# V's blocks below the diagonal in pairs of columns, row by row; 14 products of layer two in halves

## The chip, the cores and the metric

One Trainium2 chip, all 8 cores. Every core works on one batch element alone and runs the same program; no core talks to another. The metric is the time of one execution on the device, in microseconds (us), of the slowest of the 8 cores: the median of the runs. Before the change it is 120.4 us (3 runs, 119.81 to 120.43).

## The reference, cut to what matters

Two graph layers over the same adjacency matrix `adj` (per batch element 2048 x 2048), each followed by a residual and a layer norm:

```python
def L0(x, W, U, w_scale):                 # W is adj
    Ws = 0.5 * (W + W.T)
    K = Ws * sigmoid(U @ U.T)
    d = rsqrt(max(K.sum(-1), 1e-12))
    return w_scale * (K * d[:, None] * d[None, :]) @ x

def L1(nodes, edges):                     # edges is adj
    A = edges + eye(N)
    return (A @ nodes) / A.sum(-1, keepdims=True)

x = layernorm(x + L0(x, adj, U, w_scale))
x = layernorm(x + L1(x, adj))
```

x is 2048 x 64 for each batch element; all numbers are float32.

## The kernel before, in words

The host hands each core V, the transpose of its `adj`, cut into 16 x 16 blocks of 128 x 128. The whole of V (16 MiB) is loaded once and stays in SBUF in `v_sb`. A block has 128 partitions and 512 bytes in each; four block rows or block columns are a chunk, and a quad is the 4 x 4 blocks of two chunks. `block_at(r, q)` says where block (r, q) lies in `v_sb`, and the host packs V in DRAM in the order in which the loads take it.

**Loads.** The block rows are taken in groups: row 0, row 1, then two rows at a time. A tile is one group with one chunk of columns on or right of the diagonal. It has a row part (the group's rows, in that chunk) and a column part (the blocks below the diagonal that mirror them). `runs_of` cuts a part into runs of blocks that lie side by side in `v_sb`, and runs of one size that follow each other are put into one load with a count. All 45 loads of V go out on SyncE's queue (L937), in the order of the tiles, with the loads of x (L946) and of two row stretches of `adj` itself (L943) among them. Each tile has one semaphore, and whoever reads a tile waits for all of its loads (L536's strips, L755's sums).

In a quad below the diagonal the blocks lie column by column, four blocks a column (`at = b * G + a`); in a quad on the diagonal rows 0 and 1 lie row by row, and rows 2 and 3 column by column, two blocks a column. So the column part of a group of two rows comes as one load of two runs: two runs of 2048 bytes in each partition (512 KB, nine loads), or two runs of 1024 bytes where the part has half the rows (256 KB, seven loads). The row part of such a group is one run of 4096 bytes.

**Layer one.** For each strip (one block row, one chunk) PE transposes V's mirror blocks (`pe_strip`, L536), DVE adds them to V's rows (`dve_s`, L755), PE and ACT make the gate (L545, L644), DVE multiplies (`dve_k`, L767) into K, PE turns K's blocks for the other side (L571, L564), POOL makes z = d * x (L884, L889), and PE adds up the products K z in PSUM (`pe_product`, L553). The order of work is written out by hand for each engine (`PE_ORDER`, `ACT_ORDER`, `DVE_ORDER`, `POOL_ORDER`), and an engine never leaves it: a strip whose tile is late holds up all that stands behind it on PE.

**Layer two** runs straight on V (`pe_layer2`, L594): for each of the 16 block rows m, x1 of that block is the stationary operand and V's row the moving one. The columns come in four pieces: `PIECES = [(0, 0, G), (1, 0, 2), (1, 2, 3), (1, 3, G)]`, so piece 0 has 512 columns of chunk 0 and of chunk 1, piece 1 has 256 columns of chunks 2 and 3, pieces 2 and 3 have 128 of each. The two chunks of a piece (h = 0, 1) go to the two column halves of the array and run side by side:

```python
for h in range(2):
    c = 2 * pair + h
    mm = pe.matmul(y2_bank[n][C * h:C * (h + 1), 0:(q1 - q0) * P], z1[:, place(m), 0:C],
                   v_row(m, c * G + q0, c * G + q1), ...
                   tile_position=(0, C * h))
```

A step `layer<m>.<n>` in PE's order is such a pair of products. A float32 matmul shows as two MATMUL and two LDWEIGHTS instructions in the trace, so a step is four of each. `v_row` reads a row of a quad: one stretch where its blocks lie side by side, else blocks at a fixed step. Behind each piece ACT copies the sum out (L678), PE turns it back (L604), DVE makes the mean, residual and layer norm (L827 to L854) with POOL's reciprocal root (L909), and SyncE or ACT stores it (L953, L683).

Of the kernel before, what the change touches and what calls it, by code (L numbers as in the profile page):

```python
# [12 lines left out]
P = 128  # L13
N, C, R = 2048, 64, 16
NB = N // P
G = 4
CW = G * P
NC_ = NB // G
# [16 lines left out]
def group_of(m):  # L35
    return next(g for g, (first, end) in enumerate(GROUPS) if first <= m < end)


def chunk_of(m):
    return m // G  # L40
# [15 lines left out]
def place(m):  # L56


    return (chunk_of(m) // 2 * G + m % G) * 2 + chunk_of(m) % 2
# [22 lines left out]

def block_at(r, q):

    i, j, a, b = chunk_of(r), chunk_of(q), r % G, q % G
    if i < j or i == j and a < 2:
        at = a * G + b
    elif i > j:  # L90
        at = b * G + a
    else:
        at = 2 * G + b * 2 + a - 2
    return ((i * NC_ + j) * G * G + at) * P


def block_step(r, c):

    return block_at(r, c * G + 1) - block_at(r, c * G)


def runs_of(first, end, c0, c1):

    if block_step(first, c0 // CW) == P and block_step(end - 1, c0 // CW) == P:
        return [(first, end, c0, c1)]
    if first % G < 2 and block_step(first, c0 // CW) == P:
        return [(first, 2, c0, c1)] + runs_of(2, end, c0, c1)
    return [(first, end, at, at + P) for at in range(c0, c1, P)]


PARTS = []
# [2 lines left out]
for _t in TILES:  # L114
    for _part in (row_part(*_t), col_part(*_t)):
        if _part[1] <= _part[0]:
            continue
        for _run in runs_of(*_part):
            _b0, _b1, _c0, _c1 = _run
            _size = (_b1 - _b0) * (_c1 - _c0)  # L120
            if LOADS and LOADS[-1][0] == _t and LOADS[-1][2] == _size and LOADS[-1][1] + LOADS[-1][3] * _size == block_at(_b0, _c0 // P):
                LOADS[-1][3] += 1
            else:
                LOADS.append([_t, block_at(_b0, _c0 // P), _size, 1, _at])
            PARTS.append((_t, _run, _at))
            _at += P * _size
# [16 lines left out]
def strip_first(m, c):  # L143

    return max(m, c * G)


def strip_width(m, c):
    return ((c + 1) * G - strip_first(m, c)) * P
# [10 lines left out]
def turned_no(s):  # L160

    return TURNED_STRIPS.index(s)
# [157 lines left out]
def build(nc, x, v_in, w_in, u, w_scale, out):  # L320
    with ExitStack() as ctx:  # L321
        def sb(name, shape, dt=F32):
            return ctx.enter_context(nc.sbuf_tensor(name, shape, dt))
# [7 lines left out]
        v_sb = sb("v_sb", [P, NB * N])  # L331
# [21 lines left out]
        z1 = u_both[:, 0:NB * Z1 * 2].bitcast(F32).rearrange("p (n c) -> p n c", c=Z1)  # L353
        x1 = z1[:, :, 1:Z1]
        y2_bank = [acc[:, 0, :], acc[:, 1, :], banks[:, 2, :], banks[:, 4, :]]
# [77 lines left out]

        def v_row(m, q0, q1):

            at, step = block_at(m, q0), block_step(m, chunk_of(q0))
            if step == P:
                return v_sb[:, at:at + (q1 - q0) * P]
            quad_end = (chunk_of(m) * NC_ + chunk_of(q0) + 1) * G * CW
            columns = v_sb[:, quad_end - (G - q0 % G) * step:quad_end]  # L440
            return columns.rearrange("p (q m) -> p q m", m=step)[:, 0:q1 - q0, (at - quad_end) % step:(at - quad_end) % step + P]

        def strip(m, c):

            row = quad_rows(chunk_of(m), c)[:, m % G, :]
            return row[:, CW - strip_width(m, c):]
# [44 lines left out]
        def pe_wait(pe, semaphore, value):  # L491

            if passed.get(semaphore.name, 0) < value:
                passed[semaphore.name] = value
                pe.wait_ge(semaphore, value)

        def bank_of(*u):
            return banks[:, BANK[u], :]
# [86 lines left out]
        def pe_layer2(pe, m, n):  # L585
            pair, q0, q1 = PIECES[n]
            pe_wait(pe, x1_ready, m // LN1_BLOCKS + 1)
            if m == 0:
                pe_wait(pe, diag_added, NB)
                pe_wait(pe, ones_placed, 1)  # L590
                pe_wait(pe, y_out, 2 * pair + 2)
            for h in range(2):
                c = 2 * pair + h
                mm = pe.matmul(y2_bank[n][C * h:C * (h + 1), 0:(q1 - q0) * P], z1[:, place(m), 0:C],  # L594
                               v_row(m, c * G + q0, c * G + q1),
                               start=(m == 0), stop=True, skip_group_check=True, tile_position=(0, C * h))
            if m == NB - 1:
                mm.then_inc(piece_done, 1)

# [8 lines left out]
        def pe_program(pe):  # L608

            pe.wait_ge(ident_made, 2)  # L610
            pe.wait_ge(const_made, 2)
            for _ in range(WARM_UP):
                pe.matmul(acc[0:32, 0, 0:P], ones[:, :], ident[:, :], start=True, stop=True,
                          skip_group_check=True, tile_position=(0, 0))
            for kind, what in PE_STEPS:
                if kind == "strip":
                    pe_strip(pe, *what)
                elif kind == "gate":
                    pe_gate(pe, *what)
                elif kind == "prod":  # L620
                    pe_product(pe, *what)
                elif kind == "y":
                    pe_y_turned(pe, *what)
                elif kind == "layer":
                    pe_layer2(pe, *what)
                elif kind == "out":
                    pe_y2_turned(pe, *what)
                elif kind in ("move", "stat"):
                    pe_split(pe, kind, *what)
                else:  # L630
                    pe_turn(pe, (kind, what))
# [110 lines left out]
        def dve_s(v, s):  # L742
            m, c = STRIPS[s]
            first, width = strip_first(m, c), strip_width(m, c)
            v.wait_ge(tile_in[(group_of(m), c)], TILE_NEEDS[(group_of(m), c)])
            if s in LOADED_STRIPS:
                v.wait_ge(rows_in[(group_of(m), c)], 16)
                out = other = strip(m, c)
            else:
                v.wait_ge(wt_ready, turned_no(s) + 1)  # L750
                out = other = bank_of("strip", (s,))[:, 0:width]
            rows = v_row(m, first, (c + 1) * G)
            if len(rows.shape) == 3:
                out, other = (ap.rearrange("p (q m) -> p q m", m=P) for ap in (out, other))
            v.tensor_tensor(out, rows, other, ALU.add).then_inc(s_ready, 1)  # L755

        def dve_k(v, s):
# [99 lines left out]
        def dve_program(v):  # L857
            dve_setup(v)
            for kind, what in DVE_STEPS:
                if kind == "strip":  # L860
                    dve_s(v, *what)
                elif kind == "k":
                    dve_k(v, *what)
                elif kind == "degree":
                    dve_degree(v, *what)
                elif kind in ("move", "stat"):
                    dve_split(v, kind, *what)
                elif kind == "center":
                    dve_ln1_center(v, *what)
                elif kind == "scale":  # L870
                    dve_ln1_scale(v, *what)
                elif kind == "norm":
                    dve_ln2(v, *what)
                else:
                    dve_ln2_scale(v, *what)
# [132 lines left out]
```

## Time and profile before

| what | value |
|---|---|
| median of 3 runs | 120.4 us (119.81 to 120.43) |
| the profiled execution's own time | 120.51 us |
| span of its slowest core (core 7) | 118.8 us |
| spans of all cores | 117.5 to 118.8 us |
| granted TensorE clock, mean by core | 0.984 to 0.991 |
| read from HBM by that core | 19.01 MB |

The span runs from a core's first instruction to its last; the 1.7 us between it and the execution's time lie around it. Busy times of engines overlap, so they don't add up to the span. A busy PE is modelled: a matmul's time holds its way through the array, and a pipelined row of them is quicker than their sum.

### The profile page before, as it was taken

The numbers are of one execution on the slowest core, as the hardware profiler recorded it, in microseconds if no ns is written. First come the engines' busy times: TensorE is split into PE (matmuls) and PEld (weight loads), VectorE is DVE, ScalarE is ACT, GpSimd is POOL, SyncE is SP. The second block draws the span as 40 slices with busy tenths as digits, with TensorE's granted clock in tenths as the row PEclk, the third lists the DMA queues.
The fourth block names the chain that finished last, engine by engine and source line by source line (L and its number), as shares of the span: only waits on it lengthen the run. The fifth ranks groups of instructions, "written<-read, shape, count | busy, mean of one in ns | idle before, by whom it ended". The sixth has DMA issues, their size and how long they took to land.

```text
span 118.8 us, 2274 instructions; the slowest of 8 cores (117.5 to 118.8 us)
## 1 busy us (share of the span) xinstructions
PE 106.6 (90%) x734; PEld 60.9 (51%) x734; DVE 81.8 (69%) x298; ACT 51.4 (43%) x212; POOL 29.2 (25%) x62
## 2 busy tenths in 40 slices
PE   5987886879999989999999999999999999999910
PEld 4863554255735657475375384333343335679800
DVE  1898899848896569978683782307999201989871
ACT  5537986176994655567079594021100002010000
POOL 2001005060007002405125166402444200053122
PEclk9999999999999999999999999999999999999996
DMA  1789999999999999999995001400000000000301
GB/s 52 152 275 268 262 346 326 333 322 292 270 310 298 308 365 301 228 345 339 330 324 188 19 0 12 167 0 6 0 0 3 0 0 0 6 0 0 135 3 44
DMA packets 10268, 19.68 MB, mean 166 GB/s; under 512 B 1040, under 2 KB 4112, under 8 KB 10256
## 3 DMA queue, kind: packets, MB, share of 16 engines
q1 hardware_dynamic: 10112, 19.47, 52.7%
q8 instruction: 6, 0.10, 0.3%
q10 hardware_dynamic: 144, 0.07, 0.2%
q14 instruction: 6, 0.05, 0.1%
HBM read 19.01 MB, written 0.52 MB: 164 GB/s over the span
## 4 chain that ended last, share of the span: by engine, by line
PE 53%; SPq 21%; DMA 13%; DVE 5%; issue 3%; POOL 2%; POOLq 1%
PE acc L553 19%; SPq L937 19%; PE acc L594 18%; DMA v_sb<-in_v 13%; PE banks L571 7%; PE banks L536 5%; SPq L946 2%; POOL rstd L909 2%; PE banks L545 2%; PE banks L582 1%; PE banks L604 1%; DVE k_sb L842 1%; PE banks L594 1%; POOLq L321 1%; DVE k_sb L836 1%
## 5 line engine op out<-in xcount | busy, mean ns | idle before, releaser
L553 PE MATMUL acc<-k_sb,z_sb 128*64 128x512 f32 x128 | 30.6, 603 | 0.1
L665 ACT ACTIVATE k_sb<-banks 128x256 f32<-128x256 f32 (+1 forms) x71 | 23.4, 359 | 9.8 <-PE banks L571 9.6
L755 DVE TENSOR_TENSOR banks<-v_sb,banks 128x512 f32<-128x512 f32 (+3 forms) x36 | 21.1, 604 | 9.4 <-PE banks L536 9.1
L644 ACT ACTIVATE k_sb<-banks 128x512 f32<-128x512 f32 (+3 forms) x36 | 17.7, 539 | 12.9 <-PE banks L545 10.6
L767 DVE SCALAR_TENSOR_TENSOR k_sb<-banks,k_sb 128x512 f32<-128x512 f32 (+3 forms) x36 | 20.9, 598 | 2.7 <-ACT k_sb L644 2.3
L594 PE MATMUL acc<-v_sb,u_both 128*64 128x512 f32 (+1 forms) x128 | 21.3, 487 | 0.0
L536 PE MATMUL banks<-ident,v_sb 128*128 128x128 f32 x120 | 18.2, 276 | 1.7 <-DMA v_sb<-in_v 1.6
L571 PE MATMUL banks<-ident,k_sb 128*128 128x128 f32 x113 | 17.0, 278 | 1.2 <-DVE k_sb L767 1.1
L536 PEld LDWEIGHTS banks<-ident,v_sb 128*128 128x128 f32 x120 | 13.7, 140 | 6.4 <-DMA v_sb<-in_v 3.3
L571 PEld LDWEIGHTS banks<-ident,k_sb 128*128 128x128 f32 x113 | 12.6, 140 | 6.8 <-issue 2.4
L665 ACT ACTIVATION_READ_ACCUMULATOR k_sb<-banks 128x1 f32 x71 | 16.0, 227 | 0.0
L594 PEld LDWEIGHTS acc<-v_sb,u_both 128*64 128x64 f32 x128 | 9.0, 137 | 11.5 <-issue 8.6
L553 PEld LDWEIGHTS acc<-k_sb,z_sb 128*64 128x64 f32 x128 | 7.9, 136 | 13.6 <-issue 11.0
L545 PE MATMUL banks<-u_both 128*128 128x512 bf16 (+3 forms) x40 | 12.2, 350 | 2.2 <-DVE u_both L774 1.6
L895 POOL TENSOR_TENSOR v_sb<-v_sb,ident 128x128 f32<-128x128 f32 x16 | 7.2, 456 | 25.7 <-DVE banks L755 25.6
L678 ACT ACTIVATE k_sb<-acc 128x512 f32<-128x512 f32 (+1 forms) x2 | 1.0, 490 | 20.9 <-PE acc L594 20.9
L909 POOL TENSOR_TENSOR rstd<-var,minus_half 128x2 f32<-128x2 f32 (+2 forms) x4 | 4.5, 1127 | 19.2 <-DVE var L847 19.2
L882 POOL TENSOR_SCALAR d_sb<-deg 128x2 f32<-128x2 f32 (+1 forms) x9 | 2.0, 218 | 28.9 <-DVE deg L779 28.9
L903 POOL TENSOR_TENSOR rstd<-var,minus_half 128x2 f32<-128x2 f32 x8 | 5.6, 696 | 10.7 <-DVE var L806 10.7
L594 PE MATMUL banks<-v_sb,u_both 128*64 128x128 f32 x128 | 7.6, 274 | 0.0
L545 PEld LDWEIGHTS banks<-u_both 128*128 128x128 bf16 x40 | 3.6, 97 | 7.6 <-DVE u_both L774 2.7
L594 PEld LDWEIGHTS banks<-v_sb,u_both 128*64 128x64 f32 x128 | 7.0, 137 | 0.4 <-issue 0.2
(61 smaller groups left out, 95.5 us busy)
## 6 DMA issues: line engine op xcount, KB each, us to landing
v_sb<-in_v SPq DMA_DIRECT2D x21, 512.0 KB, 13.0
v_sb<-in_v SPq DMA_DIRECT2D x20, 256.0 KB, 8.0
k_sb<-in_w SPq DMA_DIRECT2D x2, 512.0 KB, 14.9
k_sb<-in_x SPq DMA_DIRECT2D x1, 512.0 KB, 3.7
v_sb<-in_v SPq DMA_DIRECT2D x2, 128.0 KB, 6.2
z_sb<-in_x SPq DMA_DIRECT2D x2, 128.0 KB, 11.9
z_sb<-in_x SPq DMA_DIRECT2D x1, 256.0 KB, 15.4
out_x<-k_sb SPq DMA_DIRECT2D x1, 256.0 KB, 2.3
```

What stands on the lines that cost most here:

```text
L536: t = pe.transpose(bank[:, q * P:(q + 1) * P], v_block(strip_first(m, c) + q, m), ident[:, :])
L545: pe.matmul(bank_of("gate", (s,))[:, 0:width], u_stat[:, m * P:(m + 1) * P], u_move[:, first * P:first * P + width], start=True, stop=True ...
L553: mm = pe.matmul(acc[C * h:C * (h + 1), pair, :], z_sb[:, place(m), :], k_row(m, 2 * pair + h), start=(m == 0), stop=True, skip_group_chec ...
L571: t = pe.transpose(bank[:, at:at + P], block_of_k(r, q), ident[:, :])
L594: mm = pe.matmul(y2_bank[n][C * h:C * (h + 1), 0:(q1 - q0) * P], z1[:, place(m), 0:C], v_row(m, c * G + q0, c * G + q1), start=(m == 0), s ...
L644: act.activation(strip(m, c), bank, ACT.Sigmoid).then_inc(gate_ready, 1)
L665: act.activation(dst, src, ACT.Copy, accum_out=row_parts[:, place(q), turned_slot(g):turned_slot(g) + 1]).then_inc(kt_kept, 1)
L755: v.tensor_tensor(out, rows, other, ALU.add).then_inc(s_ready, 1)
L767: v.scalar_tensor_tensor(out=dst, in0=both, scalar=0.5, in1=factor, op0=ALU.mult, op1=ALU.mult, accum_out=row_parts[:, place(m), slot:slot ...
L895: g.tensor_tensor(block, block, ident[:, :], ALU.add).then_inc(diag_added, 1)
L909: g.tensor_tensor(of_piece(rstd, piece), of_piece(var, piece), of_piece(minus_half, piece), ALU.pow).then_inc(rstd2_ready, 1)
L937: sp.dma_start(dst, src).then_inc(tile_in[t], 16)
```

## The change

`block_at` lays the blocks below the diagonal in pairs of columns: the two blocks of one row stand side by side, and the rows of the pair follow each other. In chunk 0 the first two columns stay as they were, column by column, because groups 0 and 1 load them one at a time. `runs_of` joins all blocks of a part into one run if they lie side by side, else it cuts by rows. Nothing else of the loads is touched: there are 45 as before, in the same order, with the same bytes and the same blocks; in the sixteen with two runs each partition now gets one run of twice the length (4096 bytes in nine, 2048 in seven).

A whole row of four blocks of such a quad no longer lies at one step, so `v_halves` cuts piece 0 of layer two into two halves of 256 columns where that is so, which is in all block rows but 0 and 1, for both chunks alike. In each half the products of h = 0 and h = 1 follow each other as before. `v_two` reads two blocks as one stretch, or at a step in the first two columns of chunk 0. In `dve_s` the three-dimensional form falls away, as two neighbours of a diagonal quad now lie side by side.

```diff
 def block_at(r, q):
     i, j, a, b = chunk_of(r), chunk_of(q), r % G, q % G
     if i < j or i == j and a < 2:
         at = a * G + b
-    elif i > j:
-        at = b * G + a
     else:
-        at = 2 * G + b * 2 + a - 2
+        first, rows = (2, 2) if i == j else (0, G)
+        if j == 0 and b < 2:
+            at = first * G + b * rows + a - first
+        else:
+            at = first * G + b // 2 * 2 * rows + (a - first) * 2 + b % 2
     return ((i * NC_ + j) * G * G + at) * P

-def block_step(r, c):
-    return block_at(r, c * G + 1) - block_at(r, c * G)
-
 def runs_of(first, end, c0, c1):
-    if block_step(first, c0 // CW) == P and block_step(end - 1, c0 // CW) == P:
+    blocks = [block_at(r, q) for r in range(first, end) for q in range(c0 // P, c1 // P)]
+    if blocks == list(range(blocks[0], blocks[0] + len(blocks) * P, P)):
         return [(first, end, c0, c1)]
-    if first % G < 2 and block_step(first, c0 // CW) == P:
-        return [(first, 2, c0, c1)] + runs_of(2, end, c0, c1)
-    return [(first, end, at, at + P) for at in range(c0, c1, P)]
+    return [(first, first + 1, c0, c1)] + runs_of(first + 1, end, c0, c1)

         def v_row(m, q0, q1):
-            at, step = block_at(m, q0), block_step(m, chunk_of(q0))
-            if step == P:
-                return v_sb[:, at:at + (q1 - q0) * P]
-            quad_end = (chunk_of(m) * NC_ + chunk_of(q0) + 1) * G * CW
-            columns = v_sb[:, quad_end - (G - q0 % G) * step:quad_end]
-            return columns.rearrange("p (q m) -> p q m", m=step)[:, 0:q1 - q0, (at - quad_end) % step:(at - quad_end) % step + P]
+            at = block_at(m, q0)
+            assert all(block_at(m, q) == at + (q - q0) * P for q in range(q0, q1))
+            return v_sb[:, at:at + (q1 - q0) * P]
+
+        def v_halves(m, q0, q1):
+            cut = q0 + 2 if q1 - q0 == G and any(block_at(m, q + 3) != block_at(m, q) + 3 * P for q in (q0, q0 + G)) else q1
+            return [(q, end) for q, end in ((q0, cut), (cut, q1)) if q < end]
+
+        def v_two(m, q, end):
+            at, step = block_at(m, q), block_at(m, end - 1) - block_at(m, q)
+            if step == (end - 1 - q) * P:
+                return v_sb[:, at:at + (end - q) * P]
+            return v_sb[:, at:at + 2 * step].rearrange("p (q m) -> p q m", m=step)[:, :, 0:P]

         # pe_layer2
-            for h in range(2):
-                c = 2 * pair + h
-                mm = pe.matmul(y2_bank[n][C * h:C * (h + 1), 0:(q1 - q0) * P], z1[:, place(m), 0:C],
-                               v_row(m, c * G + q0, c * G + q1),
-                               start=(m == 0), stop=True, skip_group_check=True, tile_position=(0, C * h))
+            for q, end in v_halves(m, 2 * pair * G + q0, 2 * pair * G + q1):
+                at = (q - 2 * pair * G - q0) * P
+                for h in range(2):
+                    mm = pe.matmul(y2_bank[n][C * h:C * (h + 1), at:at + (end - q) * P], z1[:, place(m), 0:C],
+                                   v_two(m, q + h * G, end + h * G),
+                                   start=(m == 0), stop=True, skip_group_check=True, tile_position=(0, C * h))

         # dve_s
             rows = v_row(m, first, (c + 1) * G)
-            if len(rows.shape) == 3:
-                out, other = (ap.rearrange("p (q m) -> p q m", m=P) for ap in (out, other))
             v.tensor_tensor(out, rows, other, ALU.add).then_inc(s_ready, 1)
```

## Rows read from the trace of the kernel before

**Rows 1.** The page: busy times, then 40 equal slices of the span.

```profile
PE 106.6 (90%) x734; PEld 60.9 (51%) x734; DVE 81.8 (69%) x298; ACT 51.4 (43%) x212; POOL 29.2 (25%) x62
PE   5987886879999989999999999999999999999910
DMA  1789999999999999999995001400000000000301
GB/s 52 152 275 268 262 346 326 333 322 292 270 310 298 308 365 301 228 345 339 330 324 188 19 0 12 167 0 6 0 0 3 0 0 0 6 0 0 135 3 44
```

**Rows 2.** The cores: span and mean granted clock of two of them.

```profile
core 1: 117.5 us, clock 0.989
...
core 7: 118.8 us, clock 0.991
```

**Rows 3.** The chain that ended last, core 7: start, length, what.

```profile
27.22 15.89 DMA v_sb<-in_v
...
43.15 0.66 PE banks L536 x4
...
85.06 14.79 PE acc L594 x80
...
100.44 4.47 PE acc L594 x40
...
106.19 0.18 DVE rden L827
```

**Rows 4.** PE's timeline, core 7: start, length, what, idle before and releaser.

```profile
22.57 0.44 PE L536 MATMUL banks<-ident,v_sb 128*128 128x128 f32 x2 [0.49 <-DMA v_sb<-in_v]
...
25.98 1.09 PE L536 MATMUL banks<-ident,v_sb 128*128 128x128 f32 x8 [0.72 <-DMA v_sb<-in_v]
...
42.15 0.66 PE L571 MATMUL banks<-ident,k_sb 128*128 128x128 f32 x4
43.15 0.66 PE L536 MATMUL banks<-ident,v_sb 128*128 128x128 f32 x4 [0.35 <-DMA v_sb<-in_v]
```

**Rows 5.** PE's waits, core 1, 3 to 80 us: total, times, longest.

```profile
PE banks L536 <- DMA v_sb<-in_v: 0.2, 1, 0.2
```

**Rows 6.** The page's DMA part: all packets, then issues of one size to landing.

```profile
DMA packets 10268, 19.68 MB, mean 166 GB/s; under 512 B 1040, under 2 KB 4112, under 8 KB 10256
...
v_sb<-in_v SPq DMA_DIRECT2D x21, 512.0 KB, 13.0
```

**Rows 7.** DMA from 2.0 to 2.3 us: packets, MB, share of 16 engines.

```profile
q1 hardware_dynamic: 77, 0.08, 81.4%
```

**Rows 8.** DMA from 2.9 to 3.3 us.

```profile
q1 hardware_dynamic: 40, 0.08, 52.0%
```

**Rows 9.** DMA from 75.0 to 75.4 us.

```profile
q1 hardware_dynamic: 40, 0.16, 99.4%
```

**Rows 10.** DMA from 6 to 9 us: all packets by size, then the queue.

```profile
DMA packets 457, 0.85 MB, mean 283 GB/s; under 512 B 43, under 2 KB 43, under 8 KB 457
...
q1 hardware_dynamic: 457, 0.85, 91.0%
```

**Rows 11.** DMA from 72 to 78 us, the load of x at L950.

```profile
DMA packets 145, 0.53 MB, mean 89 GB/s; under 512 B 16, under 2 KB 16, under 8 KB 144
...
q1 hardware_dynamic: 144, 0.52, 26.1%
```

**Rows 12.** PE's weight loads in the timeline, core 7, 86.3 to 90 us.

```profile
86.80 1.01 PEld L594 LDWEIGHTS acc<-v_sb,u_both 128*64 128x64 f32 x10 [0.29 <-issue]
88.09 0.14 PEld L594 LDWEIGHTS acc<-v_sb,u_both 128*64 128x64 f32 x2 [0.28 <-issue]
88.52 0.14 PEld L594 LDWEIGHTS acc<-v_sb,u_both 128*64 128x64 f32 x2 [0.28 <-issue]
```

**Rows 13.** DVE's sums L755 by form: count, busy us, mean ns, idle before.

```profile
L755 DVE TENSOR_TENSOR banks<-v_sb,banks 128x256 f32<-128x256 f32 x4 | 1.7, 429 | 0.8 <-PE banks L536 0.7
...
L755 DVE TENSOR_TENSOR banks<-v_sb,banks 128x128 f32<-128x128 f32 x4 | 1.2, 292 | 0.1
```

## The prediction

> **What bounds the kernel now.** I read the page's busy times and slices first, then the cores, the chain that ended last, PE's timeline before the chain's turns, and the DMA part in narrow windows. The reader is to see two stages. From 9 to 62 us the 16 DMA engines are busy all the time, and PE shows gaps in the first quarter; from slice 17 to slice 38 PE stands at nine tenths or more [rows 1]. So the loads set the pace at first, PE afterwards, and DVE, POOL and the last store end it: the DVE tail begins at 106.19 [rows 3].
>
> The chain says where the one hands over to the other. A load of V issued at 27.22 lands 15.89 us later, at 43.11, and PE's transposes begin at 43.15; from there the chain is PE alone until DVE's tail at 106.19, first layer one, then the products of layer two (85.06 and 100.44) [rows 3]. PE's timeline has three waits for V: 0.49 us before 22.57, 0.72 before 25.98 and 0.35 before 43.15 [rows 4]. Counted through the tiles in PE's order (strip 8, strips 10 and 11, strip 20), these are tiles (2,0), (2,1) and (3,3). Later PE finds V there. The waits also tell the cores apart: core 7 with 1.56 us of them has the longest span, 118.8, and core 1, with a single wait of 0.2, has 117.5 [rows 2, 4, 5]. So **a V that lands sooner is worth at most about 1.5 us** (118.8 to 117.5, and the 0.2), and a slower PE costs its full price behind 43 us.
>
> The sums go against the profiled execution: 120.51 us, its span 118.8 and 1.7 around it. It lies 0.1 above the median of 120.4 us.
>
> **The loads.** The same 45 issues carry the same 16 MiB. In nine loads of 512 KB each partition's two packets of 2 KB become one of 4 KB, in seven of 256 KB two of 1 KB become one of 2 KB: 9 x 128 + 7 x 128 = 2048 packets fewer than the 10268 of now [rows 6]. SyncE issues nothing more and passes no other queue.
>
> What does a packet cost? Take stretches with one size. From 2.0 to 2.3 us, 77 packets of 1 KB took 81.4% of 16 engines x 0.3 us, 50.7 ns each [rows 7]; 40 of 2 KB took 52.0% of 16 x 0.4 us, 83.2 ns [rows 8]; 40 of 4 KB 99.4% of that, 159 ns [rows 9]. So two 2 KB less one 4 KB is 166.4 - 159 = 7.4 ns, and two 1 KB less one 2 KB 101.4 - 83.2 = 18 ns. These are quiet prices. In busy stretches packets stand still at times: from 6 to 9 us 414 packets of 2 KB took 91.0% of 48 us, 105 ns each (the 43 small ones counted as nothing) [rows 10], and the load of x at 4 KB, 128 packets in 26.1% of 96 us, 196 ns [rows 11]. Two busy 2 KB less one busy 4 KB: 14 ns.
>
> A load's 128 pairs spread over 16 engines, 8 on each. So a 512 KB load is 8 x 7.4 = 0.06 us shorter (busy 0.11), a 256 KB one 8 x 18 = 0.15 us. Up to tile (3,3) five of the former and two of the latter have gone: 5 x 0.06 + 2 x 0.15 = **0.59 us, busy 0.85**. Up to tile (2,1) it is one of each, 0.20 (busy 0.26).
>
> What of it does PE get? At 25.98 it may start when (2,1) has landed: 0.20 to 0.26 sooner. At 43.15 tile (3,3) is 0.59 to 0.85 sooner, but then PE itself is late next: it comes 0.20 to 0.26 sooner and had waited 0.35, so it is ready 0.55 to 0.61 sooner; since the group of 42.15 is given 0.66 us with its way through the array [rows 4], PE may be free 0.2 earlier than the timeline's gap says. **I take 0.65**, between these and near the quiet price of the landing. What comes after moves along: later tiles gain more than this one (all sixteen loads: 9 x 0.06 + 7 x 0.15 = 1.6 us), and ACT's and DVE's work hangs on PE's.
>
> The unknown is how long packets behave when memory is busy, as no row shows 1, 2 and 4 KB side by side. Upper end: all standing still goes with the second packet, 2 x 105 - 159 = 52 ns, 0.42 us a load. Lower end, a loss: a long packet pays its busy price where two short ones paid the quiet one, 166 - 196 = -29 ns, -0.24 us a load. I take what compares like with like, 7 to 14 ns, and keep both ends for the range.
>
> The Trainium skill gives a smaller price: *DMA: Bandwidth & Descriptors*, Why small descriptors are slow (HBM only), has about 3 cycles per packet beside one for each 32 bytes. By that, 2 KB are 67 cycles and 4 KB 131, so a pair saves 2% (4 ns of the row's 166, an estimate), two of 1 KB 4%, (3,3) lands only 0.2 us sooner and the time is 120.3. The rows disagree (159 ns, not 163; 83, not 97), and I go by the rows.
>
> **The halves.** In `layer2.0` to `layer15.0` each of 14 steps issues 4 products in place of 2: 28 products, 56 MATMUL and 56 LDWEIGHTS instructions more. All lie in 85 to 99 us, where PE is the chain, so nothing covers them. What a half costs stands in the trace already, as `layer<m>.1` has 256 columns. In the weight loads' timeline, pairs of 512 columns follow each other at 0.43 us (88.09 to 88.52). From 86.80 to 88.09 stand four pairs of 256 and one of 512: (1.29 - 0.43) / 4 = 0.215 [rows 12]. Two such are 0.43 us again: weight loads and fixed costs are hidden at this length. With the digits of the rows, 28 pairs cost 28 x (0.430 - 0.429), some **0.05 us**. Upper bound from the chain, where the pieces hold small waits: 4.47 / 20 = 0.2235 a pair of 256; (14.79 - 12 x 0.2235) / 28 = 0.432 for 512 [rows 3]; 28 x (0.447 - 0.432) = 0.42 us. Lower bound nothing: the columns are the same. I take 0.05, as the first measures the spacing itself. The first two columns of chunk 0 are read at a step, as all such rows are now, so that is not new.
>
> **DVE** reads two neighbours at one stretch instead of at a step, in four diagonal strips. The stepped form took 429 ns at 256 columns and the plain one 292 at 128 [rows 13], with 558 at 384 it lies on a straight line: no cost, no gain.
>
> Sum: 120.51 - 0.65 + 0.05 = **119.9 us**.
>
> **Rivals.** *Stalls go with the packets.* If the standing still belongs to the number of packets or to jumping between two stretches 256 KB apart, (2,1) lands 0.15 + 0.42 = 0.57 us sooner, (3,3) far more than PE can use. PE then gains 0.57 + 0.35 and part of the 0.2: about 1.0 us, 119.5, near the floor of core 1. For it: 105 against 83 ns in the same form. Against: 4 KB packets stand still too, 196 against 159.
>
> *Memory is the limit, no gain.* Engines that pay less per packet only wait more for memory, V lands as before: 120.51 + 0.05 = 120.6. For it: the DMA engines' bytes fall to 228 GB/s in slice 17 though they are fully busy. Against: 365 GB/s in slice 15, so memory can give far more than the mean of the stage [rows 1]. The Trainium skill, *HBM Reference*, Specifications, has about 358 GB/s for a core where both of a pair load. By that rule nothing would be won in the fast slices; the row lies above it in slice 15 and below it in most.
>
> *Slower: long packets stand still longer.* Tile (3,3) decides: if a 4 KB packet costs over twice a 2 KB one in the same stretch, PE starts later at 43.15 by all of it. At the lower end, 5 x 0.24 us and nothing from the 1 KB loads: 1.2 us, 121.8. The busy prices, 196 against 210, speak against it, from two stretches that are not alike.
>
> **How the numbers follow.** Forecast 0.47, own range 119.7 to 120.1; stalls go 0.27; memory 0.15; slower 0.11. About 0.5% of 120.4, 0.6 us, is what a measurement can tell from no change, so faster means under 119.8. A third of the forecast's chance (0.14) and the second case lie there: 0.41. The rest of the forecast and the memory case: 0.48. Slower: 0.11. The range reaches from 119.2, past the second case, to 120.9, above the no-gain case with the 0.42 of the halves; what it leaves out is most of the slower case and a little below the floor.
>
> **What would show it.** Packets fall from 10268 by 2048, those under 2 KB from 4112 by 1792. PE's waits for V before strip 20 shrink or go, and the chain turns to PE sooner than 43.15. The products of piece 0 take about 14.8 us as before, with pairs at 0.215 us. The forecast is wrong if V's tiles land no sooner, if PE's waits are replaced by others for DVE or ACT, or if a half takes over 0.22 us.

## The result, and the profile after

The changed kernel takes 119.54 us in the median of 22 runs (119.01 to 120.47), beside 120.53 us of the kernel before in as many: ratio **0.9934, 95% interval 0.9916 to 0.9952**, 0.8 us (the two medians alone lie 1.0 us apart). 119.9 us was forecast, with a range of 119.2 to 120.9, and a ratio of 0.996 as the likeliest. The profiled execution took 119.80 us, the span of its slowest core, core 0, is 118.1.

The page first: PE's busy time, the slices and the DMA part.

```profile
PE 106.3 (90%) x790; PEld 64.5 (55%) x790; DVE 81.8 (69%) x298; ACT 51.5 (44%) x212; POOL 29.8 (25%) x62
...
PE   5967886999999999999989999999999999999910
...
DMA  2999899999999999999982003100000000000301
GB/s 54 174 268 283 279 346 299 350 326 312 328 283 328 320 338 353 301 299 325 339 296 89 0 0 115 65 0 6 0 0 3 6 0 0 0 0 6 133 0 44
DMA packets 8220, 19.68 MB, mean 167 GB/s; under 512 B 1040, under 2 KB 2320, under 8 KB 8208
...
q1 hardware_dynamic: 8064, 19.47, 52.2%
```

The packets are 2048 fewer and those under 2 KB 1792 fewer, as counted ahead [rows 6]; PE has the 56 instructions more. PE now stands at nine tenths from slice 8 on but for one slice, not from slice 17 (core 0 here, core 7 there), and the loads fade out in slice 22 with 89 GB/s in place of 188 [rows 1].

The cores, and what PE of core 2 still waits for (timeline: start, length, what, idle before and releaser):

```profile
core 0: 118.1 us, clock 0.987
core 1: 116.8 us, clock 0.995
core 2: 118.0 us, clock 0.986
...
core 7: 116.9 us, clock 0.989
```

```profile
25.56 1.09 PE L541 MATMUL banks<-ident,v_sb 128*128 128x128 f32 x8 [1.11 <-DMA v_sb<-in_v]
```

This is the one wait of 0.2 us or more for V that PE has left in all eight cores, for tile (2,1); before, all eight had such a wait, and core 7 had 1.56 us in three [rows 4]. Core 7 has none of that length and has come from 118.8 to 116.9.

Not all that a core won here came from V. Core 1 had hardly waited for it and still went from 117.5 to 116.8. Its chain begins with the load of `U`, which the change leaves as it was. Before:

```profile
0.81 2.89 DMA k_sb<-in_u
```

and after:

```profile
0.81 2.09 DMA k_sb<-in_u
```

One profile of each kernel holds such chances. Over many runs they level out: a core's span is 118.0 us in the mean of 75 runs of the kernel before (those beside the experiments) and 117.2 in the 22 of the changed one, 0.8 us less.

When does tile (3,3) land? The source view of the line that issues V's loads, cut to the last load of that tile, says when it was issued and how long it took to land. Core 1 before:

```profile
L937 SPq DMA_DIRECT2D v_sb<-in_v x1: 674/674/674, 26.5 to 26.5; - x1
...
DMA to landing us min/median/max: 15.2/15.2/15.2
```

and core 1 after:

```profile
L941 SPq DMA_DIRECT2D v_sb<-in_v x1: 671/671/671, 21.0 to 21.0; - x1
...
DMA to landing us min/median/max: 17.6/17.6/17.6
```

So it landed at 26.5 + 15.2 = 41.7 us, and now lands at 38.6. On core 6 the same two rows give 42.2 and 41.4, on core 3 41.5 and 39.6, on core 7 43.1 and 40.6; over all eight cores the semaphore's last increment in the trace comes at 42.2 and 40.5 us in the mean. Note the other half of the rows: SyncE issues this load 5 us sooner.

The chain that ended last, core 0 (start, length, what):

```profile
22.28 19.21 DMA v_sb<-in_v
...
41.54 0.66 PE banks L541 x4
...
58.71 0.39 ACT k_sb L650
59.14 0.36 DVE k_sb L771
...
84.26 14.87 PE acc L600 x136
...
99.71 4.47 PE acc L600 x40
...
105.46 0.18 DVE rden L831
```

It is the chain of [rows 3] with two differences. PE takes over at 41.54, not at 43.15, and it has hardly waited there: it was free less than 0.1 us before the load landed. And behind 58 us the chain leaves PE for a moment. The same core's timeline there:

```profile
57.93 1.29 DVE L759 TENSOR_TENSOR k_sb<-v_sb,k_sb 128x512 f32<-128x512 f32 x2 [2.33 <-DMA k_sb<-in_w]
...
59.88 0.66 PE L576 MATMUL banks<-ident,k_sb 128*128 128x128 f32 x4 [0.45 <-DVE k_sb L771]
```

DVE had waited 2.33 us for the two rows of `adj` that come by themselves (L947), and all behind it in its order was late, until PE stood still for 0.45 us. On core 7 before, DVE waited there too, but PE had work. **That load is what is late next**, and it takes back most of what the earlier V gave to core 0. The chain of core 0 before shows it:

```profile
55.09 4.44 PE acc L553 x20
...
63.50 3.58 PE acc L553 x16
```

and after, on both sides of the wait:

```profile
54.02 4.44 PE acc L558 x20
...
63.17 3.58 PE acc L558 x16
```

A lead of 1.07 us has become one of 0.33.

The products of piece 0 and the sums in DVE, by form (count, busy us, mean ns):

```profile
L600 PE MATMUL acc<-v_sb,u_both 128*64 128x256 f32 x176 | 19.4, 380 | 0.0
...
L600 PE MATMUL acc<-v_sb,u_both 128*64 128x512 f32 x8 | 1.9, 592 | 0.0
...
L759 DVE TENSOR_TENSOR banks<-v_sb,banks 128x256 f32<-128x256 f32 x4 | 1.7, 427 | 0.1
```

Eight instructions of 512 columns are left (block rows 0 and 1), and the stretch in the chain that holds the halves grew from 14.79 to 14.87 us. DVE's four sums took 427 ns in place of 429 [rows 13].

### The profile page after: what moved, and what is told of

It is laid out like the page before. It is cut to its first block, busy times and chain, and to the rows that moved or that the text cites. A ratio compares the mean times of both kernels' runs of the same rounds, so it can differ in the third digit from the quotient of the medians.

```text
span 118.1 us, 2386 instructions; the slowest of 8 cores (116.7 to 118.1 us)
## 1 busy us (share of the span) xinstructions
PE 106.3 (90%) x790; PEld 64.5 (55%) x790; DVE 81.8 (69%) x298; ACT 51.5 (44%) x212; POOL 29.8 (25%) x62
## 2 busy tenths in 40 slices
DMA packets 8220, 19.68 MB, mean 167 GB/s; under 512 B 1040, under 2 KB 2320, under 8 KB 8208
## 4 chain that ended last, share of the span: by engine, by line
PE 53%; SPq 17%; DMA 16%; DVE 5%; issue 4%; POOL 2%; POOLq 1%; ACT 0%
PE acc L558 19%; PE acc L600 18%; DMA v_sb<-in_v 16%; SPq L941 16%; PE banks L576 7%; PE banks L541 5%; POOL rstd L913 2%; PE banks L550 2%; PE banks L587 1%; SPq L950 1%; PE banks L610 1%; DVE k_sb L846 1%; PE banks L600 1%; POOLq L318 1%; DVE k_sb L843 1%
## 5 line engine op out<-in xcount | busy, mean ns | idle before, releaser
L600 PE MATMUL acc<-v_sb,u_both 128*64 128x256 f32 (+1 forms) x184 | 21.3, 389 | 0.0
L600 PEld LDWEIGHTS acc<-v_sb,u_both 128*64 128x64 f32 x184 | 13.0, 137 | 7.6 <-issue 0.9
L899 POOL TENSOR_TENSOR v_sb<-v_sb,ident 128x128 f32<-128x128 f32 x16 | 7.7, 487 | 26.1 <-DVE banks L759 26.0
## 6 DMA issues: line engine op xcount, KB each, us to landing
v_sb<-in_v SPq DMA_DIRECT2D x21, 512.0 KB, 16.5
```

The source lines that it names most:

```text
L600: mm = pe.matmul(y2_bank[n][C * h:C * (h + 1), at:at + (end - q) * P], z1[:, place(m), 0:C], v_two(m, q + h * G, end + h * G), start=(m == ...
L899: g.tensor_tensor(block, block, ident[:, :], ALU.add).then_inc(diag_added, 1)
```

## The experiments

The theory: V's tiles land sooner because fewer packets are paid, PE's waits up to tile (3,3) shrink, and the halves cost next to nothing. The rivals: the gain lies in the products or in SBUF's layout; it is the jump between two stretches of DRAM; it is SyncE's lead. (Of the seven loads of 256 KB four are row parts, those of rows 2 and 3 of the diagonal quads; the section on the kernel calls all sixteen column parts. And 14 steps of layer two are cut in halves, which are 28 products.)

**The halves alone** (e1_halves), in the kernel before:

```diff
+            cut = q0 + 2 if q1 - q0 == G and m >= 2 else q1
+            for q, end in ((q0, cut), (cut, q1)):
+                for h in range(2 if q < end else 0):
...
-                               v_row(m, c * G + q0, c * G + q1),
+                                   v_row(m, c * G + q, c * G + end),
```

> The kernel before with its old layout and its old loads; only piece 0 of layer two is cut into halves of 256 columns in block rows 2 to 15, read at a step as before. Theory (the gain is V landing sooner, the halves cost next to nothing): ratio to before 1.000 to 1.001, 120.5 to 120.6 us; at the prediction's upper bound of 0.42 us 1.0035. Rival (the gain lies in the products or in what they read): about the changed kernel's ratio, 0.993, 119.7 us.

Measured: 121.34 us, ratio 1.0057 (1.002 to 1.0095). That is more than either side had said. The stretch of products in the chain of this kernel:

```profile
85.25 14.86 PE acc L596 x136
```

0.07 us more than [rows 3], on every core. Two more runs asked where the rest could be. **The halves once more** (e8_halves_again):

> The same as e1_halves, beside the other runs of this call: e1's ratio was 1.0057 while its stretch of products had grown by 0.07 us alone. Theory (those 0.07 us are the cost, the rest is how V landed in those runs): ratio 0.999 to 1.003, the stretch at 14.86 us again. Rival (a hidden cost of the halves): again 1.004 to 1.008.

Measured: 120.96 us, ratio 1.0031 (1.0003 to 1.0058), between the theory's range and the rival's; the stretch 14.86 us. **And quarters** (e7_quarters), with three times the further products:

```diff
+            step = 1 if q1 - q0 == G and m >= 2 else q1 - q0
+            for q, end in [(q, q + step) for q in range(q0, q1, step)]:
```

> The kernel before with its layout and loads, piece 0 of layer two cut into four of 128 columns in block rows 2 to 15: 84 products more than before, where the halves had 28. Theory (a further product costs only the few ns between pairs): the stretch of PE's products in layer two grows from 14.79 us to 14.95 to 15.15, ratio 1.001 to 1.004. Rival (each further product or its instructions cost 0.7 / 28 = 0.025 us somewhere, as e1's median may say): 84 x 0.025 = 2.1 us, ratio 1.015 to 1.02.

Measured: 120.69 us, ratio 0.9988 (0.9949 to 1.0026). Its chain:

```profile
85.23 15.00 PE acc L596 x248
```

84 further products cost 0.21 us of PE, 2.5 ns each, and nothing that can be measured in the time. A hidden price of 0.025 us a product would have been 2.1 us, so it is out. That e1 and e8 came out above 1 is then not a price of their products; e8's cores waited for V for up to 2.1 us in the profile, with loads that nobody had changed. It is the slowest core of a run that is late: the mean span of all cores is 118.1 us in e1's runs and 118.2 in e8's, beside 118.0 and 118.1 for the kernel before in the runs next to them. How V lands seems to differ by that much between executions, and the intervals of 0.3 to 0.4% don't hold all of it; that is argued, not shown. A few tenths of a per cent for halves that are read at a step are not excluded.

**The loads as before, with the new layout and the halves** (e3_far):

```diff
+        if apart:
+            middle = (first + end) // 2
+            return [(first, middle, c0, c1), (middle, end, c0, c1)]
         return [(first, end, c0, c1)]
...
+        for _run in runs_of(*_part, apart=_t[0] >= 2 and below(*_part)):
```

> The changed kernel, but in the sixteen loads the two halves of a partition's run lie 256 KB (or 128 KB) apart in DRAM and come as two packets, as before the change; SBUF's layout and the halves stay. Theory and the rival of the jump: all of the gain goes, ratio 0.999 to 1.002, 120.4 to 120.8 us. Rival (the gain is the layout in SBUF or the products, not the loads): 0.993, 119.7 us.

Measured: 120.72 us, ratio 1.002 (0.9981 to 1.006). All of the gain is gone; PE waits for V again, on core 0 (total, times, longest):

```profile
PE banks L548 <- DMA v_sb<-in_v: 0.9, 3, 0.5
```

So neither the layout in SBUF nor the products bring anything. It is the loads.

**Short packets without the jump** (e2_near): each partition's two halves stand side by side in DRAM, 256 bytes apart.

```diff
+                if count == 2:
+                    src = v_in[at:at + 2 * P * (size + GAP)].rearrange("(p k m) -> p k m", p=P, k=2)[:, :, 0:size]
```

> The changed kernel, but in the sixteen loads each partition's run comes as two packets of half the length again, which lie side by side in DRAM with 256 bytes between them (2304 or 1280 bytes from start to start). SBUF's layout and the halves stay. Theory (the number of packets counts): tile (3,3) lands as late as before, ratio 0.998 to 1.002, 120.3 to 120.8 us. Rival (the jump between two stretches 256 KB apart was what cost): the ratio of the changed kernel, 0.993, 119.7 us. In between, 0.995 to 0.997, both count.

Measured: 120.85 us, ratio 1.0008 (0.9972 to 1.0044): as before the change. **The jump is not what cost; the number of packets is.**

**Which loads count** (e5_early_far and e6_late_far): the long form for one part of the sixteen only.

```diff
-        for _run in runs_of(*_part):
+        for _run in runs_of(*_part, apart=_t[0] >= 2 and below(*_part) and _t <= (3, 3)):   # e5; e6: _t > (3, 3)
```

> The changed kernel, but the loads up to tile (3,3) (five of 512 KB, two of 256 KB) come as two packets a partition again, 256 or 128 KB apart; the nine loads behind it stay long. Theory (V's landing up to (3,3) ends PE's waits, behind it PE is the chain): most of the gain goes, ratio 0.998 to 1.002, 120.3 to 120.9 us. Rival (the whole stage counts, DVE's waits for adj's rows and tiles (5,2) and later too): half of the gain stays, 0.996 to 0.997.

> The other way round: loads up to tile (3,3) long as in the changed kernel, the nine behind it as two packets a partition. Theory: the gain stays, ratio 0.993 to 0.995, 119.8 to 120.0 us; with PE sooner at (3,3) and later tiles late as before, some of it may be caught by tile (5,2), at which core 6 waited before: 0.995 to 0.996. Rival (the whole stage counts): 0.996 to 0.998.

Measured: with the seven loads up to (3,3) short again 120.89 us, ratio 1.0014 (0.9982 to 1.0047); with only the nine behind it short 119.6 us, 0.9907 (0.9874 to 0.994). The one has lost all, the other nothing. PE's waits for V, on core 6 of e5 and on core 7 of e6, the most of each:

```profile
PE banks L548 <- DMA v_sb<-in_v: 1.1, 2, 0.6
```

```profile
PE banks L548 <- DMA v_sb<-in_v: 0.6, 1, 0.6
```

In e5 six of the eight cores wait for V, in e6 two. The rival that the whole stage counts falls: the packets spared behind (3,3) bring nothing in time.

**More packets yet** (e9_near4): four a partition, side by side but for 256 bytes.

```diff
+            near = _t[0] >= 2 and below(*_part)
+            if near:
+                LOADS[-1][2:4] = _size // CUT, CUT      # CUT = 4
```

> The changed kernel, but in the sixteen loads each partition's run comes as four packets of a quarter of the length (1024 or 512 bytes) side by side in DRAM but for 256 bytes: 4096 packets of V more than before the change, 1792 of them up to tile (3,3), 112 an engine. Theory with the prediction's quiet price (18 ns a packet of 1 KB spared, some 8 ns one of 512 bytes): tile (3,3) lands some 1.7 us later than before, 44.6 us in the mean of the cores, and the time grows by about that: ratio 1.010 to 1.016. Theory with the price that the change itself showed on the slowest engine (1.6 us for 56 packets an engine, 29 ns each): 3.2 us later, 46 us, ratio 1.022 to 1.03. Rival (engines' lag has nothing to do with the number of packets): below 1.005.

Measured: 122.03 us, ratio 1.0137 (1.0065 to 1.0209). The time is where the quiet price had put it, but not by the way described: (3,3) landed at 41.5 us in the mean, no later than before (42.2), though the mean of its 32 increments came later, at 39.1 in place of 38.4. PE waited at other tiles, on core 0:

```profile
25.45 1.09 PE L549 MATMUL banks<-ident,v_sb 128*128 128x128 f32 x8 [0.98 <-DMA v_sb<-in_v]
...
32.10 1.09 PE L549 MATMUL banks<-ident,v_sb 128*128 128x128 f32 x8 [0.57 <-DMA v_sb<-in_v]
...
50.67 0.66 PE L549 MATMUL banks<-ident,v_sb 128*128 128x128 f32 x4 [0.88 <-DMA v_sb<-in_v]
```

These are (2,1), (2,3) and (4,3), 2.4 us together. That more packets cost time is confirmed, from four runs; which tile pays is not fixed by their count.

**Is it SyncE's lead?** With fewer packets SyncE issues (3,3) at 21 to 23 us in place of 26 to 27, as if the queue held a number of packets, not of bytes. e10_held takes most of that lead away and keeps the packets long:

```diff
+                k = TILES.index(t)
+                if k >= 11 and (n == 0 or LOADS[n - 1][0] != t):
+                    sp.wait_ge(tile_in[TILES[k - 5]], TILE_NEEDS[TILES[k - 5]])
```

> The changed kernel with its loads, but from tile (2,3) on SyncE issues a tile's loads only when the tile five before it has landed: (3,3) goes out when (2,1) has landed, as about happened before the change (issued at 25.5 to 27.2 us with (2,1) landing at 25.9; in the changed kernel it goes out at 20.7 to 22.3). The packets stay long. Theory of the packet price (a packet spared is time spared on the engine that moves it): nothing changes, ratio 0.991 to 0.995. Rival (the queue holds so many packets; with longer ones SyncE runs further ahead, and that lead is what brings V sooner): the gain goes, 0.998 to 1.002.

Measured: 119.37 us, ratio 0.9871 (0.982 to 0.9922). The median from issue to landing of the loads of 512 KB, 16.5 us in the changed kernel, shows it:

```profile
v_sb<-in_v SPq DMA_DIRECT2D x21, 512.0 KB, 12.0
```

The gain stays: (3,3) goes out at 24.2 us in the mean of the cores, in place of 21.9, and lands at 40.3, no later than the 40.5 of the changed kernel. So the lead is only a trace of the shorter queue. The ratio lies below the theory's range, and its interval reaches into it. The gain may be a little more than in the changed kernel itself, but the two were not timed side by side, and their intervals touch.

**Longer still** (e4_tiles): V lies in SBUF in the order of the tiles, so a tile is one load and one run in each partition, up to 8192 bytes, 3072 packets of V in place of 5760.

```diff
+    _load = [_t, len(ORDER) * P, 0, 1, _at]
...
+    for _b0, _b1, _c0, _c1 in (row_part(*_t), col_part(*_t)):
+        for _r in range(_b0, _b1):
...
+            for _q in range(_c0 // P, _c1 // P):
+                ORDER[(_r, _q)] = len(ORDER)
...
+def block_at(r, q):
+    return ORDER[(r, q)] * P
```

> V in SBUF in the order of the tiles: row part and column part of a tile side by side, one load and one run in a partition for each tile (24 loads, up to 8192 bytes in a packet, 3072 packets of V in place of 5760 in the changed kernel). Layer two has one half more (block row 1). Theory (each packet has a price and V's landing sets the first stage): V lands 1 to 2 us sooner than in the changed kernel; as most of PE's waits for V are gone there already, only cores 0, 2 and 6 still gain: ratio 0.988 to 0.993, 119.0 to 119.6 us. Rival (all that was to be had came from the jump): as the changed kernel, 0.993.

Measured: 119.29 us, ratio 0.9892 (0.9846 to 0.9938). Its page and its cores, the slowest and the fastest:

```profile
DMA  3998999999999999999970004200000000000301
GB/s 93 213 269 224 310 310 323 337 362 275 316 348 314 380 326 327 364 311 332 302 273 6 0 0 85 96 6 0 0 0 3 6 0 0 0 0 6 134 0 45
DMA packets 5196, 19.68 MB, mean 167 GB/s; under 512 B 704, under 2 KB 1472, under 8 KB 4032
```

```profile
core 0: 117.1 us, clock 0.989
...
core 4: 117.6 us, clock 0.988
```

V is in at the end of slice 21, no core waits 0.2 us for it anywhere, and the cores lie within 0.5 us. **With the hold as well** (e11_tiles_held):

> e4_tiles (one load a tile, up to 8192 bytes a packet) with the same hold: SyncE, which there was some ten tiles ahead, is held to five. Theory of the packet price: as e4_tiles, ratio 0.987 to 0.991. Rival of the lead: most of it goes, 0.996 to 1.002; were both at work, 0.992 to 0.995.

Measured: 119.34 us, ratio 0.9867 (0.9823 to 0.9912). Again the lead is worth nothing: (3,3) goes out at 22.7 us in place of 11.5, and lands at 38.5 in place of 38.3. Both are at least as fast as the changed kernel, and e11's interval lies wholly below its; how much faster they are, runs side by side would have to say.

## Why the prediction was right, and where it was not

**What bounds the kernel** held: loads first, PE behind them. e5 and e6 show it sharply, since the gain hangs wholly on the loads up to (3,3), the tile that the chain had named. But 117.5, the span of core 1, was no floor, as four cores of the changed kernel lie at 116.7 to 116.9; on core 1 the sooner load of `U` is enough to explain it.

**The loads' term was too small.** Two packets against one were priced at 7.4 and 18 ns from quiet stretches, and that made (3,3) land 0.59 to 0.85 us sooner. It landed 0.8 to 3.1 us sooner on the four cores above, 1.7 in the mean of all eight. The price is not what failed. This row of the kernel before, on core 7, answers to the last one of the page above, on core 0:

```profile
q1 hardware_dynamic: 10112, 19.47, 52.7%
```

52.7% of 16 x 118.8 us is 1001.7 us of packets. Cores differ by more than 1% here, so one core against another says little. Over all eight the same row gives 1008 us in the mean before (1000 to 1018) and 983 after (977 to 987): 25 us spared by 2048 packets, 12 ns each. The quiet prices make 12 ns of this mix too, (9 x 7.4 + 7 x 18) / 16, and 1.6 us for an engine in the mean.

A tile has landed when the last of 16 engines has its part in, and the prediction gave that engine the share of a mean one. The 32 increments of the tile's semaphore tell the two apart. Take the three profiles with long early loads (the changed kernel, e6, e10) against the six with short ones (e1, e3, e5, e7, e8 and the kernel before). At (2,1) the mean increment came 0.3 us sooner, where 0.20 to 0.26 was forecast, and the last one 0.7. At (3,3) the mean came 1.0 sooner, where 0.59 to 0.85 was forecast, and the last 1.6. So the step that failed is "A load's 128 pairs spread over 16 engines, 8 on each. So a 512 KB load is 8 x 7.4 = 0.06 us shorter": fair for a mean engine at (2,1), somewhat low at (3,3), and about half or less of what the tile gained.

**What PE gets of it** was bounded at 0.55 to 0.61 us, with 0.2 more where a matmul's way through the array is counted as busy, because PE itself would be late next. That bound rested on (2,1) landing 0.20 to 0.26 us sooner, the same mean share, and it did not hold. On core 7, from whose rows it was worked out, PE started its next long row of products at

```profile
55.50 4.51 PE L553 MATMUL acc<-k_sb,z_sb 128*64 128x512 f32 x20
```

before, and after at

```profile
53.59 4.51 PE L558 MATMUL acc<-k_sb,z_sb 128*64 128x512 f32 x20
```

That is 1.91 us sooner, and the span fell by as much. The time fell less, as it is that of the slowest core. In the changed kernel's profile these are core 0, where `adj`'s rows were late for DVE, and core 2 with its 1.11 us at (2,1); they ended 0.2 and 0.3 us sooner than before. The prediction said that later loads move along and hold nothing up. On core 0 one did: the prediction had not followed DVE's order there, though it had named waits for DVE among the signs of being wrong.

**The halves** were put at 0.05 us, 0.42 at most: 0.08 in the chain of the changed kernel, 0.07 in e1 and e8. What stood in the trace already, the steps with 256 columns, was the right price. **DVE's stepped reads** were worth 2 ns each, nothing, as said.

**The rivals.** That memory is the limit fell: V is in sooner, and the loads' last slice shows it. The Trainium skill's *HBM Reference*, Specifications, puts a core at about 358 GB/s where both of a pair load; by that rule the fast slices could not rise. They did not: the fastest slice of a core moved 365 to 386 GB/s over the eight cores before the change and 353 to 379 after it. On the figure itself the trace does not agree over the 3 us of a slice, as all eight cores lay above it in slice 15 before the change; over 6 us, from 40 to 46, they moved 347 to 365 GB/s, which is at it. What rose is the mean of the stage, with the same bytes in less time. The jump fell with e2. The slower rival, long packets that stand still longer, did not show: with the long packets the engines were busy for 25 us less. The Trainium skill's *DMA: Bandwidth & Descriptors*, Why small descriptors are slow (HBM only), has a fixed overhead of about 3 cycles a packet, of which the prediction had made some 4 ns for a pair, an estimate, and 120.3 us. The trace does not agree: 12 ns a packet are three times as much.

The time came out 0.4 us below the forecast and inside the range. Within 0.5% had been given 0.48 and faster 0.41; it is faster by 0.66%, so the less likely of the two came. That the sum came so near is in part luck: two of its steps were too small for the core on which they were worked out, and in the changed kernel's profile other cores, held up by something else, set the time.

## What to carry to other kernels

Where loads set the pace, count packets as well as bytes: each had a price here that narrow windows with packets of one size showed. But a tile lands with its slowest engine, and a price times the mean share was about half or less of what tile (3,3) gained. Work the sum out on more than one core, as the time is that of the slowest. Then ask who is late next, engine by engine along its order, and look for the point at which the chain leaves the DMA: the loads up to it, seven of sixteen here, held all of the gain.

## What the runs showed of the hardware that was not expected

SyncE's lead goes with packets, not with bytes. The last load of (3,3) is issued at 29.7 us in e9, 26.7 before the change, 21.9 after it and 11.5 in e4, with 14364, 10268, 8220 and 5196 packets in the kernel and the same bytes. The 512 KB loads take 13.0 us from issue to landing in the median before [rows 6] and 16.5 after, as they are issued sooner and yet land only a little sooner; with most of the lead taken away it is 12.0, at no loss of time. A long time from issue to landing was no sign of a slow load here.

The sixteen increments of a tile's semaphore for each of its loads lie far apart. For tile (3,3) the first of its 32 came at 35.1 us in the mean of the cores and the last at 42.2 before the change, and at 35.1 and 40.5 after it: the engine that is ahead has won nothing, the one that is behind 1.7 us. In e9 it is the other way round: the first came at 36.9 in the mean and the last at 41.5. In six profiles with the early loads as before (e1, e3, e5, e7, e8 and the kernel before) the last came at 41.5 to 42.5 us, in the changed kernel, e6 and e10 at 40.3 to 40.5. Why the engine behind gains more than its packets' price, and why four packets in e9 did not set it back at this tile, stays open; no run here tells the engines apart.
